# Two batches staggered from one attention layer to the rotation, and attention score sums moved to TensorE

**Profile.** One profiled execution on the slowest core, in us unless ns is written; L12 is line 12 of the kernel. 1 busy time (PEld: TensorE's weight loads), 2 busy tenths in 40 slices (PEclk: granted clock), 3 DMA queues, 4 the chain that ended last, 5 costly groups with the idle time before them and its releaser, 6 DMA issues.

```text
span 680.3 us, 8304 instructions
## 1 busy us (share of the span) xinstructions
PE 535.5 (79%) x2697; PEld 329.1 (48%) x2697; DVE 451.1 (66%) x937; ACT 302.9 (45%) x432; POOL 294.1 (43%) x660
## 2 busy tenths in 40 slices
PE   4789899999878956542235986579999998999997
PEld 4457354454343724221134475254555554467676
DVE  6473888888345489999988265578888895232212
ACT  2431777777645360101243411326777776631321
POOL 4687868888767878887600200211112200101000
PEclk9886999999988995655557995689999999999999
DMA  8100040000040010000034000000000000000000
GB/s 233 32 8 23 6 128 6 5 5 5 5 157 4 3 48 2 2 2 1 0 87 193 1 1 0 0 1 0 1 1 0 1 1 1 1 0 1 18 0 18
DMA packets 16857, 17.06 MB, mean 25 GB/s; under 512 B 12000, under 2 KB 14800, under 8 KB 16336
## 3 DMA queue, kind: packets, MB, share of 16 engines
q10 hardware_dynamic: 3552, 9.76, 4.7%
q1 hardware_dynamic: 13264, 6.78, 3.8%
HBM read 14.84 MB, written 0.59 MB: 23 GB/s over the span
## 4 chain that ended last, share of the span: by engine, by line
PE 63%; DVE 24%; ACT 6%; issue 5%; DMA 1%; ACTq 1%; DVEq 0%
PE psum L570 10%; PE psum L558 9%; PE psum L612 9%; PE psum L594 8%; PE psum L542 7%; PE psum L363 6%; PE psum L625 5%; DVE nmx L1118 4%; DVE ws L1167 3%; DVE ws L1203 2%; DVE oT L1184 2%; DVE tmp L1209 2%; ACT ws L1462 2%; PE psum L483 2%; PE psum L490 1%
## 5 line engine op out<-in xcount | busy, mean ns | idle before, releaser
L1118 DVE TENSOR_REDUCE nmx<-psum 128x1 f32<-128x512 f32 x256 | 174.0, 689 | 44.9 <-PE psum L570 42.5
L1462 ACT ACTIVATE ws<-psum 128x1024 f32<-128x1024 f32 x128 | 130.2, 1024 | 56.6 <-PE psum L542 54.9
L570 PE MATMUL psum<-km,q 128*128 128x512 f32 x256 | 115.1, 459 | 14.9 <-DVE nmx L1118 9.3
L570 PEld LDWEIGHTS psum<-km,q 128*128 128x128 f32 x256 | 49.9, 197 | 84.3 <-DVE nmx L1118 57.9
L542 PE MATMUL psum<-q,km 128*128 128x512 f32 x256 | 81.8, 403 | 6.2 <-DVE xe L1082 4.4
L558 PE MATMUL psum<-ws 128*32 128x512 f32 x512 | 68.2, 604 | 7.9 <-ACT ws L1462 5.5
L363 PE MATMUL psum<-tB,WB 96*128 96x512 f32 (+1 forms) x92 | 71.1, 773 | 0.0
L1577 ACT ACTIVATE G<-psum 128x512 f32<-128x512 f32 (+1 forms) x60 | 35.8, 596 | 68.8 <-PE psum L363 68.6
L594 PE MATMUL psum<-tA,WA 128*128 128x512 f32 (+1 forms) x120 | 63.6, 611 | 3.0 <-ACT G L1577 1.5
L1633 POOL TENSOR_TENSOR inv<-prow,power 64x3 f32<-64x3 f32 x63 | 55.3, 877 | 23.9 <-DMA prow<-gv 19.4
L1608 POOL TENSOR_SCALAR km<-k_tmp,neg_lo 128x512 fp32r<-128x512 f32 x16 | 25.1, 1568 | 91.6 <-DVE k_tmp L1098 90.8
(11 more groups left out here) (234 smaller groups left out, 910.2 us busy)
## 6 DMA issues: line engine op xcount, KB each, us to landing
ws<-in_skew_w ACTq DMA_DIRECT2D x1, 2048.0 KB, 8.1
WA<-in_wa SPq DMA_DIRECT2D x1, 1818.0 KB, 12.8
G<-in_ada ACTq DMA_DIRECT2D x3, 592.0 KB, 5.7
W<-in_w SPq DMA_DIRECT2D x1, 1440.0 KB, 15.9
ws<-in_wb SPq DMA_DIRECT2D x1, 1363.5 KB, 9.1
WA<-in_wa ACTq DMA_DIRECT2D x1, 952.0 KB, 7.7
W<-in_w ACTq DMA_DIRECT2D x2, 360.0 KB, 10.1
W<-in_wb ACTq DMA_DIRECT2D x1, 714.0 KB, 5.8
```

The source lines that it names most:

```text
L570: pe.matmul(o, q1[:, i % 2, qt * 128:(qt + 1) * 128], km[:, i % 3, c, :], start=True, stop=True).then_inc(filled[k], 1)
L1118: dve.tensor_reduce(nmx[:, g % 2, part * 4 + c:part * 4 + c + 1], o, AX.X, ALU.max, negate=True).then_inc(empty(job), 1)
L1462: act.activation(Pb[:, buf], psum[:, 2 * pr:2 * pr + 2, :], ACT.Exp, scale=float(D) ** -0.5).then_inc(empty(job), 1)
```

**Starting point.**

- time, median of 3 runs: 684.98 us (680.67 to 685.1)
- the profiled execution's own time: 682.41 us
- span of the profiled execution: 680.3 us
- mean granted TensorE clock: 0.873
- PE, DVE, ACT, POOL busy: 535.5, 451.1, 302.9, 294.1 us

**Task.**

```python
# layer 0: attention over the 512 tokens of a batch, 16 heads of 9, then an MLP (144 -> 576 -> 144, tanh gelu)
h = modulate(layernorm(x), shift_msa, scale_msa)
x = x + gate_msa * attention(h)
x = x + gate_mlp * mlp(modulate(layernorm(x), shift_mlp, scale_mlp))
# layer 1: attention over the 16 HEADS of each token, out.transpose(0, 2, 1, 3).reshape(n, t, d), then an MLP (erf gelu)
attn = softmax(einsum('nthd,ntkd->nthk', q * scale, k)); out = einsum('nthk,ntkd->nthd', attn, v)
# layer 2, the rotation: U, _ = qr(P); R = expm(A(cond))
z = x @ U;  x = x + (z @ R - z) @ U.T
# layer 3: attention as in layer 0, then a mixture of 4 experts, top 2
```

**Patch.** From the end of layer 0's attention to the rotation, the two batches are moved apart: while one batch's tiles are in the heads, the other's norm, MLP or projection stands between them in the queues. Batch 0's projection, norm and features for the MLP go into the last units of layer 0's attention (as layer 2 has them already). In the heads, the sums over the 9 features move from VectorE (a reduction of 2304 elements a tile) to TensorE: 9 matmuls with the identity add up into one PSUM bank (`head_scores`), and VectorE takes the maximum from there. The products are laid out feature by feature for that. Square roots are taken batch by batch. In token attention each head's mask is waited for apart, and the first six units use four banks for the maxima instead of two. Buffers get new homes (layer 2's conditioning weights, head keys, denominators, tail scratch), the raw generators take one bank for each part, and layer 2's weights are loaded from ScalarE's queue. The diff is cut to its core.

```diff
         Gf = G[:].rearrange("p b m q -> p (b m q)")
-        adaA = [Gf[:, 0:1184], Gf[:, 2368:3552], Gf[:, 3456:4640]]
-        adaB = [Gf[0:32, 1184:2080], Gf[0:32, 3552:4448], ws[0:32, 7168:8064]]
+        WA = sb("WA", [128, COLS[2]])
...
+        adaA = [Gf[:, 0:1184], Gf[:, 2368:3552], WA[:, COLS[0]:COLS[0] + 1184]]
+        adaB = [Gf[0:32, 1184:2080], Gf[0:32, 3552:4448], spare[0:32, 1024:1920]]
         skA = ws[:, 0:4096]
...
+        hk = WA[:, 0:T * C].rearrange("p (t c) -> p t c", t=T)
...
-        hden = Gf[:, 4640:4640 + T * H].rearrange("p (t h) -> p t h", t=T)
-        hmax = Gf[:, 4800:4800 + 2 * H].rearrange("p (t h) -> p t h", t=2)
+        hden = WA[:, 3200:3200 + T * H].rearrange("p (t h) -> p t h", t=T)
...
+        def mask_ready(eng, n, i, c):
+
+            unit = n // 2 * 8 + i
+            if n == 0:
+                eng.wait_ge(km_act, masks_on_act(n, unit) + HEAD_ORDER.index(c) + 1)
+            elif c < MASKS_ON_ACT[n]:
+                eng.wait_ge(km_act, masks_on_act(n, unit) + c + 1)
+            else:
+                eng.wait_ge(km_pool, masks_on_pool(n, unit) + c - MASKS_ON_ACT[n] + 1)
+
...
+                if i == 0 and kb == 0:
+                    pe.wait_ge(drained[2 * half + 1], uses[2 * half + 1])
                 claim(("st", n, i, kb, half), 2 * half)
...
-                for c in ((0, 2, 1, 3)[j],):
-                    if n == 0 and qt == 0 and c == GR - 1:
-                        pe.wait_ge(km_act, masks_on_act(n, i + 1))
-                    k = 4 + j % 2
+                for c in (HEAD_ORDER[j],):
+                    if qt == 0:
+                        mask_ready(pe, n, i, c)
+                    k = (4, 5, 2, 3)[j] if 4 * i + qt < SCORES_AFTER else 4 + j % 2
                     o = claim(("mx", n, i, qt, c), k)
...
+            def head_scores(j, between=()):
+
+                pe.wait_ge(hprod_done, j + 1)
+                o = claim(("hs", j), 4)
+                for d in range(D):
+                    last = pe.matmul(o[:, 0:H * H], ident[:], prod[j % 2][:, d * H * H:(d + 1) * H * H], start=(d == 0), stop=(d == D - 1))
+                    if d == D - 1:
+                        last.then_inc(filled[4], 1)
+                    if d == D // 2:
+                        for k in between:
+                            exponential(k)
+
+            def heads():
+
+                for j in range(4):
+                    head_values(j)
+                head_scores(0)
+                feature_rows(2, 1, 6)
+                feature_tails(2, 1, 7)
+                norm_bound(0)
+                head_scores(1)
+                norm_bound(1)
+                hidden(0, 0, 1, 2, (6, 7))
+                head_scores(2)
+                back(0, 0, 1, 1, (6, 7))
+                exponential(0)
+                head_scores(3)
+                exponential(1)
+                feature_rows(3, 1, 6)
+                feature_tails(3, 1, 7)
+                for k in (2, 3, 4):
+                    exponential(k)
+                head_values(4)
+                head_values(5)
+                exponential(5)
+                head_values(6)
+                head_values(7)
+                exponential(6)
+                head_scores(4, [7])
+                exponential(8)
+                head_scores(5, [9])
+                feature_rows(4, 0, 6)
+                feature_tails(4, 0, 7)
+                exponential(10)
+                head_scores(6, [11])
+                exponential(12)
+                exponential(13)
+                for pair in range(2):
+                    projection(1, 4, pair, 6)
+                head_scores(7, [14])
+                for k in (15, 16, 17, 18):
+                    exponential(k)
+                feature_rows(5, 0, 6)
+                feature_tails(5, 0, 7)
+                ada_vectors(2, 0)
+                exponential(19)
+                exponential(20)
+                ada_vectors(2, 1)
+                exponential(21)
+                exponential(22)
+                gate_vectors(2)
+                exponential(23)
+
+            def after_heads():
+
+                feature_rows(4, 1, 2)
+                feature_tails(4, 1, 3)
+                exponential(24)
+                exponential(25)
+                for pair in (2, 3):
+                    projection(1, 4, pair)
+                exponential(26)
+                pe.wait_ge(w2_in[1], 16)
+                hidden(1, 0, 0, 5)
+                exponential(27)
+                feature_rows(5, 1, 2)
+                feature_tails(5, 1, 3)
+                back(1, 0, 0, 0, (4, 5), range(4))
+                hidden(1, 0, 1, 5, mids=range(4, 9))
+                feature_rows(6, 0, 0)
+                feature_tails(6, 0, 1)
+                back(1, 0, 1, 1, (4, 7), range(9, 13))
+                mid(MID_END - 1)
+                subspace_vectors()
+                feature_rows(6, 1, 2)
+                feature_tails(6, 1, 3)
+                subspace_map()
+                pe.wait_ge(m_done, 2)
+                for pair in range(T // 2):
+                    pair_mm(("rot",), 6, pair, 4 + pair, MA[:, pair // 2, :], MB[:, pair // 2, :])
+
...
-                        elif n == NL - 1 and u == UNITS - 3:
+                        elif u == UNITS - 3:
                             feature_rows(s + 1, 0, 7)
-                        elif n == NL - 1 and u == UNITS - 2:
+                        elif u == UNITS - 2:
                             feature_tails(s + 1, 0, 7)
                         if maxima:
                             mx_mm(n, *maxima, 2 * half + 1)
                     if u < T // 2:
                         value_mm(n, s, u)
-                    if n == NL - 1 and u == UNITS:
-                        pe.wait_ge(wb_done, 4 + LOW_PIECES)
+                    if u == UNITS:
+                        if n == 0:
+                            pe.wait_ge(rest_in, 16)
+                        pe.wait_ge(wb_done, 4 + LOW_PIECES if n else 2)
                         for pair in range(2):
                             projection(n, s + 1, pair)
-                    if n == NL - 1 and u == UNITS + 3:
+                    if u == UNITS + 3:
                         feature_rows(s + 2, 0, 4)
                         feature_tails(s + 2, 0, 5)
                     if n == NL - 1 and u == UNITS + 6:
                         logits(s + 2, 0, 4)
...
+            gate_vectors(0)
+            pe.wait_ge(wa_in[0], 16)
+            pe.wait_ge(wb_done, 1)
+            attention_mm(0, 0)
+            pe.wait_ge(w2_in[0], 16)
+            hidden(0, 0, 0, 2)
+            feature_rows(1, 1, 6)
+            feature_tails(1, 1, 7)
+            pe.wait_ge(ones_set, 1)
+            back(0, 0, 0, 0, (4, 5))
+            for pair in (2, 3):
+                projection(0, 1, pair)
+            for part in range(2):
+                generators(part)
+            feature_rows(3, 0, 4)
+            feature_tails(3, 0, 5)
+            pe.wait_ge(wa_in[1], 16)
+            pe.wait_ge(wb_done, 3)
+            heads()
+            after_heads()
...
-            sp.wait_ge(top_step, ROT)
-            sp.wait_ge(head_norm, T)
-            sp.wait_ge(x_done, 8)
-            sp.wait_ge(wb_done, 3)
-            n = NL - 1
-            sp.dma_start(raws[n][0:96, 0:COLS[n]], t[f"wb{n}"]).then_inc(raw_in[n], 16)
-            sp.dma_start(WAs[n][:, 0:COLS[n]], t[f"wa{n}"]).then_inc(wa_in[n], 16)
-            sp.dma_start(W2s[n][:], t[f"w2{n}"]).then_inc(w2_in[n], 16)
...
+            def reciprocal_root(span):
+
+                norms[0] += 1
+                r, d, v = rstd[:, span], dev[:, span], vare[:, span]
+                dve.wait_ge(rstd_done, norms[0])
+                then(dve.reciprocal(r, d))
+                then(dve.scalar_tensor_tensor(d, r, -0.5, r, ALU.mult, ALU.mult))
+                then(dve.tensor_tensor(d, d, v, ALU.mult))
+                then(dve.scalar_tensor_tensor(r, d, 1.5, r, ALU.add, ALU.mult))
...
-                    if n == NL - 1:
-                        if u == UNITS - 3:
-                            main_rows(s + 1, n, None, 0)
-                        if u == UNITS - 1:
-                            tail_rests(s + 1, 0)
-                        if u == UNITS:
-                            residual(("proj", n), n, 0, 0)
-                            statistics(0)
-                        if u == UNITS + 2:
-                            normalise(0, by_pool=True)
-                        if u == UNITS + 3:
-                            mains(s + 2, n, 2, [0])
-                    if n == 0 and u == 4:
+                    if u == UNITS - 3:
+                        main_rows(s + 1, n, None, 0)
+                    if u == UNITS - 1:
+                        tail_rests(s + 1, 0)
+                    if u == UNITS:
+                        residual(("proj", n), n, 0, 0)
+                        statistics(0)
+                    if u == UNITS + 2:
+                        normalise(0, by_pool=n == NL - 1)
```

(328 more changed lines are left out.)

417 lines of the change are left out of this document (100 added, 317 removed).

**Estimate beforehand.** The prediction took VectorE to bound the heads, with little to do around the part before them. Its terms, 27 - 15 + 16 + 3 = 31 us saved, led to 654 us, range 636 to 678.

**Outcome.** The kernel now needs 4.8% less time.

The changed kernel takes 649.85 us (median of 4 runs, 647.12 to 652.1) beside 682.83 us for the kernel before (4 runs, 679.43 to 685.1): a ratio of 0.952, with a 95% interval of 0.946 to 0.958. Ratios and intervals leave out an execution that lies over 1.5% above the fastest of the same kernel; in this document that is one, of the kernel with layer 2's weight load held back. The profiled execution took 647.12 us, with a span of 645.3 us, 35.0 us under the span before.

What follows compares the result with a forecast made beforehand.

Steps and rivals of the forecast that it cites:

- The stretch from the end of layer 0's attention to layer 2's first matmul: 239 us before the change, in three parts: 27 us gained ahead of the heads, 15 lost in them, 16 gained behind.
- The starts of the two token attentions: Start of both attentions: masks waited for apart and four banks may give 3 us.
- The forecast's part ahead of the heads: Attention's end to first head tile: only batch 0 must be through its MLP, 27 us in place of 54.
- The heads: Heads, 104 us before: reduction gone, but returned work, score sums and waits added; net growth about 15 us.
- The reduction's 20 us: In the heads: VectorE's reduction over features goes, 8 x 2.54 = 20 us saved.
- The work that came back to VectorE: In the heads: batch 1's norms, residuals and feature copies, and batch 0's of layer 1, an estimated 25 us.
- For waits: In the heads: maxima and exponential steps wait behind the score sums in TensorE's order, 10 us added.
- The forecast's strongest case against itself: Heads: TensorE at half clock, 8 us per score sum, stalls of 6 us a tile; heads grow 65 us, time near 704.
- The part behind the heads: Projection, norm, MLP and rotation: batch 0's MLP runs beside batch 1's projection and norm; 81 becomes about 65 us, gain 16.

**Why the prediction was right in its time and wrong in three of its steps.**

The forecast was 654 us in a range of 636 to 678; the kernel takes 649.85 us, 33 us less than before. The direction and the size came out, but the sum did so by luck, since its misses cancelled. The stretch from the end of layer 0's attention to layer 2's first matmul was priced at 28 us (a gain of 27 ahead of the heads, a loss of 15 in them, a gain of 16 behind them) and gave 11.0 us in the profiled executions. The starts of the two token attentions were priced at 3 us and gave 24.3.

- **The main cause.** Most of the gain is made at the starts of the token attentions. With the new start alone (conditioning matmuls of the next layer moved to the attention's tail, masks waited for one by one, four banks for the first maxima) the old kernel took 661.2 us beside 682.5, a ratio of 0.969 (0.965 to 0.973): 21 of the 33 us. The first output tile of layer 0 came at 92.9 us before the change and at 70.8 us after it. With banks and masks put back into the changed kernel it came at 82.0 us; with the conditioning matmuls put back at 83.6 us, of which about 9 us are theirs and 3.8 us were lost ahead of them at a lower granted clock. The step that failed is the size of this term, which left out the moved conditioning matmuls and put too little on banks and masks. In a pipeline that fills over six units the old kernel's TensorE spent about 7 us (52.5 to 59.4 us, at a granted clock of 0.50 from 55 us on) on conditioning matmuls while VectorE had almost nothing to reduce, and the first maxima waited for all masks of a unit and for two banks. In the tail the same matmuls cost next to nothing: from its first to its last output tile the attention took 103.2 us with them there and 102.8 us without.
- **The sums on TensorE are the second cause.** With the sums alone put back on VectorE the changed kernel took 661.7 us, 12 us more, and the heads 123.9 us in place of 108.5. From the attention's end to layer 2's first matmul that kernel took 233.9 us in place of 227.6, so the traces show 6 us as the sums'. The profiled execution was also 4.8 us late ahead of the heads already, in code that is the same, and how much of the 12 us between the medians is such chance stays open.
- **The staggering of the batches brought little, and nothing that the times tell apart.** With the start and the staggering but VectorE's sums the time was 661.7 us (0.969), and with the start alone 661.2 us (0.969). In the traces the staggering shortens the stretch from the attention's end to layer 2's first matmul from 239.6 to 233.9 us. The forecast's part ahead of the heads was right in itself: 53.5 us between attention and heads became 25.6, a gain of 28 where 27 was said. But the heads are bound by VectorE, and the norms and residuals that were taken from ahead of them came back inside: with the sums left on VectorE the heads grew from 102 to 124 us. The sums on TensorE without the staggering were not run, so what each of the two is worth without the other is open.
- **The heads** were forecast to grow by 15 us and grew by 6. The reduction's 20 us went as forecast. The work that came back to VectorE was estimated at 25 us and was 18.7: it was busy for 99.5 us of the heads before and for 97.9 us after the change. For waits 10 us were allowed, and its idle time in the heads grew by 7.9 us (2.6 to 10.5), of which it waited 1.9 us for the sums and 3.9 us for the exponential's steps. So the term that was mis-sized is the returned work. The forecast's strongest case against itself, TensorE at half clock and stalls of 6 us a tile in the heads, did not come: with the sums TensorE was busy for 79% of the heads in place of 38%, and its mean granted clock there was 0.80 in place of 0.55.
- **The part behind the heads did not shrink.** It was to go from 81 to 65 us, since batch 0's MLP runs beside batch 1's projection. From the last head output to layer 2's first matmul it grew from 83.0 to 93.5 us. The MLP was never most of it: an inverse of 14 dependent steps and the rotation take 52.5 us before and 54.1 us after the change. The MLP's matmuls stand between these steps in TensorE's order, and they make up 26% and 27% of the chain of work there (their short tail matmuls not counted). The inverse can't begin before GpSimd's factorisation ends. That had ended 47 us ahead of its use before (334.2 and 381.0 us). In the changed kernel all else came early and the factorisation came late, at 347.2 us, since the layer-2 weight load now runs in the middle of it: one link of its chain took 10.5 us. With the load held back the factorisation ended at 338.3 us, but batch 1's square root, queued behind batch 0's gelus on ScalarE, then held the inverse until 342.2 us. With the root moved ahead of the gelus as well it began at 340.0 us. The times of these two, 646.6 and 645.1 us, lie below 649.85, but their intervals overlap that of the change, so how much of this reaches the end stays open.

**What to carry to other kernels.**

Look at how a software pipeline fills: work of another stage inside its first units, or a wait for a whole set where one member is enough, delays everything behind it, and in this kernel the tail took the same work for 0.4 us. Work moved from ahead of a stage into that stage pays little if the stage is bound by the engine that the work needs: here 28 us were gained ahead of the heads and 22 lost in them. Before the busiest path is shortened, look for the chain with the next latest end (here a row-by-row factorisation on GpSimd, with 47 us of slack), and see that no large load is moved into the middle of it. When a single trace shows a stage later than another trace, see first whether the shift began ahead of the edited code.

**What the runs showed of the hardware that was not expected.**

- A row of about 1 KB that lands in 1.9 us by itself took up to 10.5 us as a link of the chain while a load of 4.73 MB ran from another engine's queue.
- Sums of 9 blocks of 256 float32 columns through the identity kept TensorE busy for 4.5 us a tile, where VectorE's reduction of the same 2304 elements takes 2.54 us; they paid here because VectorE had other work meanwhile and waited only 1.9 us for all of them.
- The granted clock was higher where TensorE had more work, but not throughout: between 260 and 290 us it was busy for 22.7 of 30 us in the changed kernel at a granted clock of 0.85, and for 12.6 us with the sums back on VectorE at 0.61; in the changed kernel's next 20 us it was busy for 16.3 us at 0.50.
- The clock granted early in layer 0's attention differed between executions of the same code: between 20 and 50 us it was 1.00 in the changed kernel and 1.00, 0.94 and 0.89 in three kernels that differ from it only behind this stretch (weight load held back, square root moved as well, sums back on VectorE). The attention's last output tile came at 174.0, 175.5, 178.6 and 178.8 us, in the same order.
